# Shifted relative attention on one Trainium2 core: a new order of steps for maxima, exponentials and the preparation of heads

**Profiler page.** How to read it: one execution, slowest core, us unless ns; L and a number is a source line. 1 busy time by engine, 2 the same in 40 slices (tenths; PEclk the granted TensorE clock), 3 DMA queues, 4 the chain that set the end, 5 groups by cost and what they waited for, 6 DMA issues and landing times.

```text
span 2639.9 us, 40396 instructions
## 1 busy us (share of the span) xinstructions
PE 2241.9 (85%) x15616; PEld 1287.7 (49%) x15616; DVE 1545.3 (59%) x3074; ACT 1156.4 (44%) x1861; POOL 726.7 (28%) x1035
## 2 busy tenths in 40 slices
PE   4886788887846788788899699899899999999888
PEld 1332455555523444444466234344566666656555
DVE  5674676667556566565455565402477676776564
ACT  1564355555511344356333155522355454545432
POOL 2543333233003464534000222000222323232123
PEclk9997899999967899899899799899999999999999
DMA  4210010000007232320200222000255453554332
GB/s 176 94 49 10 17 23 19 17 22 21 9 30 219 65 103 68 92 56 3 89 1 1 85 67 60 2 27 0 68 173 170 132 173 121 162 161 135 114 82 64
DMA packets 173470, 196.69 MB, mean 75 GB/s; under 512 B 47338, under 2 KB 144030, under 8 KB 168414
## 3 DMA queue, kind: packets, MB, share of 16 engines
q1 hardware_dynamic: 173278, 194.11, 24.2%
HBM read 93.46 MB, written 92.08 MB: 70 GB/s over the span
## 4 chain that ended last, share of the span: by engine, by line
PE 41%; DVE 4%; issue 2%; DMA 2%; ACT 2%; POOL 1%; SPq 0%; POOLq 0%; DVEq 0%; ACTq 0%
PE PS L2254 5%; PE PS L2276 4%; PE PS L2034 4%; PE PS L2261 4%; PE PS L1888 2%; PE PS L2233 2%; PE PS L1878 2%; PE PS L1876 2%; PE PS L556 2%; PE PS L2293 1%; PE PS L2239 1%; PE PS L539 1%; PE PS L520 1%; PE PS L2288 1%; PE PS L543 1%
## 5 line engine op out<-in xcount | busy, mean ns | idle before, releaser
L1237 ACT ACTIVATE AR<-PS 128x1024 f32<-128x1024 f32 x160 | 162.3, 1023 | 144.4 <-PE PS L1002 143.1
L1115 DVE TENSOR_REDUCE AR<-PS 128x2 f32<-128x768 f32 (+1 forms) x192 | 159.3, 864 | 111.6 <-PE PS L984 81.6
L2409 ACT ACTIVATE AR<-PS,AR 128x512 f32<-128x512 f32 x256 | 173.4, 684 | 112.5 <-DVE AR L2342 112.5
L694 ACT ACTIVATE AR<-PS 128x1024 f32<-128x1024 f32 x160 | 163.1, 1024 | 129.1 <-PE PS L543 70.0
L2342 DVE TENSOR_REDUCE AR<-PS 128x2 f32<-128x1024 f32 x128 | 156.7, 1224 | 11.1 <-DVE PS L2339 0.5
L2460 POOL TENSOR_TENSOR RA<-AR,RA 128x288 f32<-128x288 f32 x128 | 89.1, 696 | 237.4 <-ACT AR L2409 237.4
L2254 PE MATMUL PS<-AR 64*128 64x200 f32 (+2 forms) x1280 | 147.7, 358 | 2.7 <-ACT AR L2409 2.7
L1778 POOL TENSOR_TENSOR AR<-AR 128x1024 f32<-128x1024 f32 x32 | 75.4, 2357 | 236.9 <-DVE AR L1614 236.9
L2261 PE MATMUL PS<-CC,AR 128*128 128x128 f32 x1024 | 138.8, 279 | 0.9 <-DVE RA L2348 0.9
L2261 PEld LDWEIGHTS PS<-CC,AR 128*128 128x128 f32 x1024 | 113.3, 141 | 42.0 <-issue 37.2
L2254 PEld LDWEIGHTS PS<-AR 64*128 64x128 f32 x1280 | 103.4, 187 | 52.6 <-issue 43.3
(11 more groups left out here) (351 smaller groups left out, 5166.8 us busy)
## 6 DMA issues: line engine op xcount, KB each, us to landing
ZD<-RC SPq DMA_DIRECT2D x32, 1152.0 KB, 4.2
AR<-ZD SPq DMA_DIRECT2D x32, 640.0 KB
ZP<-AR SPq DMA_DIRECT2D x128, 160.0 KB, 2.6
SP<-AR SPq DMA_DIRECT2D x40, 384.0 KB, 2.6
AR<-SP SPq DMA_DIRECT2D x128, 96.0 KB
RA<-SP SPq DMA_DIRECT2D x32, 384.0 KB
SP<-AR SPq DMA_DIRECT2D x40, 256.0 KB, 2.9
RC<-RC SPq DMA_DIRECT2D x64, 130.0 KB
```

The source lines that it names most:

```text
L694: e.activation(self.PT[m % 6], C.PS[:, 2 * s:2 * s + 2, :], ACT.Exp).then_inc(S["s_turned"].sem, 1)
L1115: i = e.tensor_reduce(nm[:, :, 4 * up + q:4 * up + q + 1], src[:, :, a:a + wd], AX, ALU.max, negate=True)
L1237: e.activation(self.PT[m % 6], C.PS[:, 2 * s:2 * s + 2, :], ACT.Exp).then_inc(S["s_turned"].sem, 1)
L2409: i = e.activation(self.PP[n % 5][:, hh, 16:528], C.bank[2 * (n % 2) + hh], ACT.Exp, bias=self.NMX[n % 4][:, hh:hh + 1], accum_out=self.DE ...
```

**Old kernel.**

| what | value |
|---|---|
| time, median of three runs | 2649.47 us |
| profiled execution, its own time | 2641.66 us |
| span of the profiled execution | 2639.9 us |
| mean granted clock of TensorE | 0.926 |
| PE busy over the span | 2241.9 us (85%) |
| DVE / ACT / POOL busy over the span | 1545.3 / 1156.4 / 726.7 us |
| this stage: first linear map | 758.5 us |
| this stage: first score matmul to start of the last | 815.1 to 1224.6 us |
| this stage: first to last exponential | 853.1 to 1256.0 us |

**Reference program.**

```python
Q, K, V = heads(x @ Wq), heads(x @ Wk), heads(x @ Wv)
r = _sinusoid_rel_pos(S, dk)
term1 = jnp.einsum('bhqd,bhkd->bhqk', Q, K)
term2 = jnp.einsum('bhqd,kd->bhqk', Q, r)
term3 = jnp.einsum('hd,bhkd->bhk', u, K)[:, :, None, :]
term4 = jnp.einsum('hd,kd->hk', v, r)[None, :, None, :]
scores = (term1 + term3 + _rel_shift(term2 + term4)) / jnp.sqrt(jnp.asarray(dk, dtype=x.dtype))
attn = jax.nn.softmax(scores, axis=-1)
out = jnp.einsum('bhqk,bhkd->bqhd', attn, V).reshape(B, S, H * dv)
return out @ Wo + bo          # _rel_shift pads, reshapes and slices; the caller adds x and takes a layer norm
```

**Change tried.** The lag `D` becomes 20. The old `rows` step is divided: `rows` stays at `t % 10 == 2`, and a new step `flip` at `t % 10 == 6` holds the matmul that turns the maxima, ScalarE's copy and the transfers. Before the loop only the first group of the first block is prepared; the second group, and the three parts of `beside`, come inside. The first group's linear maps use six different banks in place of bank 7 alone. Long steps (`beside`, `proj`, `fin`) become several steps. The memsets move to GpSimd or into the loop. Preparation steps and closing steps are taken at seven of ten fills (all of the first eleven) rather than at five of ten, and the closing steps go first.

```diff
     def order(self):
-        D, N = 18, 160
+        D, N = 20, 160
...
-        begin = ahead(0)
-        for i, x in enumerate(begin):
-            plan += x
-            if i % 5 == 4:
-                plan += [("fetch", 2 * (i // 5)), ("fetch", 2 * (i // 5) + 1)]
-        plan.append(("beside", 0))
+        sa = lambda x, p: ("sa", 0, 0, x, p)
+        plan = [("tabs",), ("lk", 0, 0), ("ls", 0, 0, 0), sa(0, 0), ("lw", 0, 0, 0), sa(0, 1), ("ls", 0, 0, 1), sa(1, 0),
+                ("lw", 0, 0, 1), sa(1, 1), ("lu", 0, 0), sa(2, 0), sa(2, 1), ("fetch", 0), ("fetch", 1)]
+
+        def ahead(b, gi):
+            return [[("lk", b, gi), ("sb", b, gi, 0)], [("ls", b, gi, 0)], [("lw", b, gi, 0), ("sb", b, gi, 1)],
+                    [("ls", b, gi, 1)], [("lw", b, gi, 1)], [("lu", b, gi), ("sb", b, gi, 2)]]
+
+        beside = lambda b: [[("beside", b, x)] for x in range(3)]
         for t in range(N + D + 5):
             m = t - D
...
-            if at == 0:
-                todo = ahead(b + 1) if b + 1 < NB else []
+            if t == 0:
+                todo = ahead(0, 1) + [[("fetch", 2), ("fetch", 3)]] + beside(0)
+            if at == 2 and b + 1 < NB:
+                todo += ahead(b + 1, 0) + ahead(b + 1, 1)
+            if at == 32 and b + 1 < NB:
+                todo += beside(b + 1)
...
-                        post += [[(s, k // 4)] for s in ("proj", "fin", "turnx")]
+                        post += [[(s, k // 4)] for s in ("ot", "proj", "ln", "fin", "turnx")]
             if 10 <= t < N + 10 and t % 10 == 2:
                 plan.append(("rows", t // 10 - 1))
-            if t % 2 == 1:
-                if todo:
+            if 10 <= t < N + 10 and t % 10 == 6:
+                plan.append(("flip", t // 10 - 1))
+            elif t % 10 in (0, 1, 3, 5, 7, 8, 9) or t < 11:
+                if post:
+                    plan += post.pop(0)
+                elif todo:
                     plan += todo.pop(0)
-                elif post:
-                    plan += post.pop(0)
-                if at == 39 and b + 1 < NB:
-                    plan.append(("beside", b + 1))
...
-        elif kind == "rows":
+        elif kind == "flip":
             k, = key
-            b, c = k // 4, k % 4
             w.wait_ge(S["g_rows"], k)
             e.matmul(b7[0:48, 0:128], self.MP[k % 2].rearrange("p a r -> p (a r)"), W["idb"], start=True,
-                     stop=True).then_inc(S["t_rows"].sem, 1)
+                     stop=True).then_inc(S["t_flip"].sem, 1)
...
-            e.memset(self.vp, 0.0).then_inc(vi.sem, 1)
-            w.wait_ge(vi, part=1)
-            e.memset(self.vp[:, :, 8:9], 1.0).then_inc(vi.sem, 1)
-            for _, KS in self.CK:
-                i = e.memset(KS[96:99, :, :], 1.0)
-            i.then_inc(vi.sem, 1)
+            e.memset(self.CK[key[0]][1][96:99, :, :], 1.0).then_inc(S["v_init"].sem, 1)
...
+    def linear(self, *step):
+
+        return self.C.bank[self.early.slot[step] if step in self.early.slot else 7]
```

More of the change, by code:

```diff
@@ L859, in __init__ @@
         self.parts = {
[L860 to L865, removed]
+            "t": {"lk": 1, "ls": 1, "lw": 1, "beside": 1, "scores": 1, "flip": 1, "turned": 1, "group": 1, "value": 1, "piece": 1,
+                  "ot": 1, "proj": 1, "turnx": 1},
+            "v": {"init": 1, "lk": 1, "ls": 1, "lw": 1, "lu": 1, "sa": 1, "beside": 4, "scores": 1, "rows": 2, "value": 1, "first": 1,
+                  "piece": 4, "proj": 1, "ln": 3, "fin": 2},
+            "s": {"sa": 1, "flip": 1, "turned": 1, "take": 1, "first": 1, "ot": 1, "ln": 1, "turnx": 1},
+            "g": {"tabs": 4, "lw": 1, "sb": 4, "rows": 4, "turned": 1, "proj": 1},
         }
@@ L876, in __init__ @@
         stored = lambda b, gi, x: (S["y_store", gi, x], b)
[L877 to L881, removed]
-        self.slots = Turns(self.plan, 3, {"scores": S["v_scores"], "turned": S["s_turned"]})
-        self.seven = Turns(self.plan, 1, {"lk": S["v_lk"], "ls": S["v_ls"], "lw": S["v_lw"], "beside": S["v_beside"], "rows": S["s_rows"],
-                                          "value": S["v_value"], "piece": S["v_piece"], "proj": S["v_proj"], "turnx": S["s_turnx"]})
@@ L886, in order @@
-    def order(self):
-        D, N = 18, 160
[L888 to L895, removed]
-        begin = ahead(0)
-        for i, x in enumerate(begin):
-            plan += x
-            if i % 5 == 4:
-                plan += [("fetch", 2 * (i // 5)), ("fetch", 2 * (i // 5) + 1)]
-        plan.append(("beside", 0))
+        splits = [("split", *s[1:4]) for s in self.plan if s[0] == "sb" or s[0] == "sa" and s[4] == 0]
@@ new lines, in __init__ @@
+        self.ft = Turns([s for s in splits if s[3] != 1], 2, {"split": self.done})
+        self.rst = Turns(splits, 2, {"split": self.done})
+        self.pt = Turns(splits, 2, {"split": stored})
+        self.slots = Turns(self.plan, 3, {"scores": S["v_scores"], "turned": S["s_turned"]})
+        ahead = {"lk": S["v_lk"], "ls": S["v_ls"], "lw": S["v_lw"]}
+        first = [s for s in self.plan if s[0] in ahead and s[1:3] == (0, 0)]
+        self.early = Turns(first, 6, ahead)
+        self.seven = Turns([s for s in self.plan if s not in first], 1, {
+            **ahead, "beside": S["v_beside"], "flip": S["s_flip"], "value": S["v_value"], "piece": S["v_piece"], "ot": S["s_ot"],
+            "proj": S["v_proj"], "turnx": S["s_turnx"]})
@@ new lines, in order @@
+    def order(self):
+        D, N = 20, 160
+        post, todo = [], []
+        sa = lambda x, p: ("sa", 0, 0, x, p)
[5 more added lines that the diff above has]
+        beside = lambda b: [[("beside", b, x)] for x in range(3)]
@@ L911, in order @@
                 plan.append(("scores", t))
-            if t == 8:
+            if t in (1, 3, 5, 7):
+                plan.append(("init", t // 2))
+            if t == 20:
                 plan.append(("weights",))
-            if at == 0:
-                todo = ahead(b + 1) if b + 1 < NB else []
+            if t == 0:
[4 more added lines that the diff above has]
+                todo += beside(b + 1)
             if m >= 4 and m % 2 == 0 and m < N + 4:
@@ L937, in order @@
         return plan
-    seven_kinds = ("lk", "ls", "lw", "beside", "rows", "value", "piece", "proj", "turnx")
+    def linear(self, *step):
+        return self.C.bank[self.early.slot[step] if step in self.early.slot else 7]
     def tensor(self, e, w):
@@ L949, in on_tensor @@
         b7, b6 = C.bank[7], C.bank[6]
-        if kind in self.seven_kinds:
+        if step in self.seven.before:
             w.wait_ge(*self.seven.freed(*step))
@@ L953, in on_tensor @@
             b, gi = key
-            e.matmul(b7, W["WkX"][:, 128 * gi:128 * gi + 128], C.XT[:, b, 0:512], start=True, stop=True).then_inc(S["t_lk"].sem, 1)
+            e.matmul(self.linear(*step), W["WkX"][:, 128 * gi:128 * gi + 128], C.XT[:, b, 0:512], start=True,
+                     stop=True).then_inc(S["t_lk"].sem, 1)
         elif kind in ("ls", "lw"):
@@ L957, in on_tensor @@
             wq = W["WqX" if kind == "ls" else "WqS"][:, 128 * gi:128 * gi + 128]
-            e.matmul(b7, wq, C.XT[:, b, up:512 + up], start=True, stop=True).then_inc(S["t_" + kind].sem, 1)
+            e.matmul(self.linear(*step), wq, C.XT[:, b, up:512 + up], start=True, stop=True).then_inc(S["t_" + kind].sem, 1)
         elif kind == "beside":
-            b, = key
+            b, part = key
             qn = W["WqX"].rearrange("p (g c) -> p g c", g=2)[:, :, 0:64]
             kn = W["WkX"].rearrange("p (g c) -> p g c", g=2)[:, :, 0:64]
[L963 to L968, removed]
+            o, x = ((0, qn), (1, kn), (1, self.wv))[part]
+            for k in range(4):
+                i = e.matmul(b7[:, 128 * k:128 * k + 128], C.XT[:, b, 128 * k + o:128 * k + 128 + o], x, start=True, stop=True)
+            i.then_inc(S["t_beside"].sem, 1)
         elif kind == "scores":
@@ L973, in on_tensor @@
             w.wait_ge(S["y_fetch", k % 4], k)
+            w.wait_ge(S["v_lw"], 0, 0, 1)
             w.wait_ge(*self.slots.freed(*step))
@@ L996, in on_tensor @@
             w.wait_ge(S["y_rows", k % 2], k)
+            w.wait_ge(S["v_init"], 3)
             w.wait_ge(*self.slots.freed(*step))
@@ L1028, in on_tensor @@
             i.then_inc(S["t_piece"].sem, 1)
-        elif kind == "proj":
+        elif kind == "ot":
             b, = key
@@ L1033, in on_tensor @@
                 i = e.transpose(b7[:, 128 * q:128 * q + 128], self.on[:, 128 * q:128 * q + 128], C.ident)
-            i.then_inc(S["t_proj"].sem, 1)
-            w.wait_ge(S["s_proj"], b)
+            i.then_inc(S["t_ot"].sem, 1)
+        elif kind == "proj":
+            b, = key
+            w.wait_ge(S["s_ot"], b)
             for q in range(NT):
@@ L1058, in on_vector @@
         if kind == "init":
-            vi = S["v_init"]
-            e.memset(self.vp, 0.0).then_inc(vi.sem, 1)
-            w.wait_ge(vi, part=1)
-            e.memset(self.vp[:, :, 8:9], 1.0).then_inc(vi.sem, 1)
```

(172 more changed lines are left out.)

**Outcome.** The edit saved 3.0% of the run time.

The kernel after takes 2568.64 us (median of four runs, 2566.34 to 2569.72), against 2648.58 us for the kernel before (median of four). The ratio is 0.9697, 95% interval 0.9672 to 0.9722: 80 us, or 3.0%, faster. It was forecast at 2581 us.

What follows compares the result with a forecast made beforehand. TensorE, running strictly in plan order, was taken to set the loop's order, held by waits for GpSimd. 28 + 45 + 8 - 9 - 4 = 68 us, so 2649 becomes about 2581 us, 8 times in 10 between 2548 and 2615.

Steps and rivals of the forecast that it cites:

- What bounds the loop: In the 160 score fills (409 us), TensorE runs in plan order and stands 61.8 us in 16 waits for GpSimd.
- 45 us of those 61.8 come back: At the matmul turning the maxima, now four fills behind the request: about 45 us regained, GpSimd's busy queue keeping the rest.
- the route to a slower kernel: Turned maxima two fills (5.1 us) late for all 16 chunks, GpSimd's queue keeping 61.8 us: 2716 us; slower 0.03.
- 8 us from the clock: In the loop, steadier work keeps the granted clock nearer 0.96 than 0.91: perhaps 8 us more.
- 28 us from a shorter front: Before the loop: without the second group, one shared bank and memsets ahead, the loop begins some 28 us sooner.
- 9 us back for the work moved inside: In the loop: eight matmul steps of the second group move inside, about 1.1 us each at full clock, costing 9 us.
- 4 us for the longer tail: After the score fills: two more fills of lag lengthen the part without scores by about 4 us.
- What could have gone wrong: In the first 30 fills: GpSimd, with a third group to split, delays the masks, so the gain falls short of 68 us.

**Why the prediction held, and which of its terms were mis-sized.**

The time was forecast at 2581 us and came out at 2568.6: 80 us gained where 68 were expected. The main cause of the outcome is the matmul that turns the row maxima, which TensorE now meets four fills after GpSimd was asked for them rather than at once. With that step put back alone the new kernel took 2625 us, 56 us more. With that step alone moved (and the lag raised to 20) the old kernel took 2601 us, 45 us less, and its score fills took 372 us, nearly the same as in the new kernel (371) and not the 420 of the old one.

Below, the front is the stretch from the first linear map of the stage to its first score matmul, the loop that from there to the last score matmul, and the tail that from there to the next stage.

- **What bounds the loop.** The forecast said that TensorE, executing in plan order, is held in 16 waits of 61.8 us by GpSimd. This was right: they vanish with the change and come back, as 57.1 us, when the step is put back. Two readings were slightly off: the score fills of the old kernel take 419.7 us, 2.62 us each, and not 409; and one of the 16 waits, of 2.7 us, lies in the tail.
- **45 us of those 61.8 come back.** The size held by luck. The forecast had GpSimd's queue keep the remaining 17 us. In fact GpSimd's part went wholly, and 15.8 us came as waits for the maxima on their way back from memory: 61.8 - 15.8 = 46. The cause of most of it is the order on SyncE's queue, where the transfer of the maxima stood behind a store of parts that GpSimd had not finished, 7 us late in the case looked at. With the maxima put ahead of such stores the waits fell to 5.2 us, and the kernel took 2562.5 us. The forecast named this return trip only as the route to a slower kernel, with the maxima late for all 16 chunks, and gave it no term in the sum; they were late for four. This is the step whose reasoning failed.
- **8 us from the clock.** The forecast expected steadier work to keep the granted clock higher. It did, and the size was too small: TensorE's busy time in the loop fell by 12.2 us with 21 more recorded matmuls in it, at a granted clock of 0.96 against 0.90. This too hangs on the waits at the turned maxima: with that step put back the same matmuls took 344.1 us at 0.91, not 326.9, and with it alone moved in the old kernel they took 325.1 us at 0.94, not 339.1. The linear map shows the two levels: two matmuls take 2.05 us at 0.5, which is 1.2 GHz, and 1.12 us at 2.4 GHz. The Trainium skill, "TensorE: Matmul & The Clock Gate", in its part on the clock gate, says that the gate passes either 4 or 8 of 8 pulses; the stretches of the profile that show 0.50 and 1.00 agree, and those between are averages.
- **28 us from a shorter front.** The forecast had the second group of heads, the shared bank and the memsets leave the front. It was 31.5, so the size was nearly right, but its parts were not as argued. Of the 31.5 us, 16.2 were gained up to the fetches of the first group and 15.3 behind them. The second group filled 25.3 us of the old front, and put back into the new one it adds only 12.4 us, and 7 us to the whole time: there it holds the loop back for 20.6 us, and 8.3 of them are needed anyway for the first group's way through memory. Putting the five early maps back into one bank cost 4.6 us of the front and 8 to 9 us of the time. Taking VectorE's memsets out of the old kernel's front shortened it by 9.0 us and the program by nothing (2648.9 us, ratio 0.9994), as the first exponential came only 0.7 us sooner. These parts were measured in different kernels and add up to 26.0; 5.5 us are not assigned to any.
- **9 us back for the work moved inside.** The forecast counted eight matmul steps at about 1.1 us each. This was too much: with the second group in front the loop took 368.4 us and with it inside 370.9, so it costs 2.5 us there. It was priced at TensorE's time per matmul, in fills whose pace TensorE alone does not set: VectorE is busy 44.2 of the first 53.5 us and TensorE 34.6.
- **4 us for the longer tail.** It was 0.9 us. The price of two more fills of lag was right by itself: with the lag of 20 and the maxima turned at once the tail took 47.4 us, 3.9 more than in the old kernel. But one of GpSimd's waits, 2.7 us, lay in the tail and went with the others, and the forecast had booked all of them in the loop.
- **What could have gone wrong.** The forecast feared that GpSimd, with a third group to split early, would delay the masks. TensorE waits for them 3.0 us in two waits in the new loop, so this cost little.

By stretches the forecast had 28 (front) + 45 + 8 - 9 = 44 (loop) - 4 (tail) = 68 us, and the traces have 31.5 + 48.8 - 0.9 = 79.4 us. In the loop alone the waits for GpSimd at the turned maxima went from 59.1 us to none and those for the returned maxima grew from 1.1 to 14.2, which is 46.0 us gained; the busy time gave 12.2; and TensorE's other idle time grew by 9.4 us, of which the largest part is 6.6 us for VectorE's first addition of `beside`, now inside the loop. That makes the 48.8.

What stays open is how much of the 45 us in the old kernel comes from raising the lag from 18 to 20, as it was not run by itself. The new kernel with the maxima turned at once has the lag of 20 too, and its loop is no shorter than the old one (423.0 against 419.7 us), so the lag alone can't carry it.

**What to carry to other kernels.**

Where an engine in plan order waits for a small result of a slower engine, ask for the result early and take it a few fills later; here the distance was worth 48 us of the loop, and the shortening and spreading of the other steps without it nothing. The time between the turned maxima and their use shrinks by as much, so the lag may have to grow with it. Then look at what stands in front of the result in every other queue that it passes, the DMA queue first: a store that waits for data holds up a transfer that is ready. Work moved out of the front of a loop is worth what it uncovers, and not its own length; here a second group that filled 25.3 us of the old front was worth 7 us.

**What was not expected of the hardware.**

VectorE's memset of three partitions of 2048 bf16 elements takes 1.76 us, just as one of 128 partitions of 2048 float32 elements does, so the four memsets of three rows each cost 7.1 us of a busy engine. Both are in the timeline of the kernel before, at the start of the stage:

```profile
759.10 1.76 DVE L1060 MEMSET AR<- 128x2048 f32 x1 [2.46 <-ACT XT L1757]
...
761.58 1.76 DVE L1064 MEMSET RA<- 3x2048 bf16 x1 [0.48 <-issue]
```

The Trainium skill, "VectorE: DVE Perf Modes", in its section on zero memsets, says that the time goes by elements whatever the type; the two equal durations in this trace agree.

With 9.0 us cut from the front of the stage, by moving these memsets in the old kernel, the first exponential stayed nearly where it was, at 852.4 us against 853.1: VectorE's busy time between the first score matmul and it grew from 28.9 to 35.1 us.
